# Two layer norms and a projection spread over a round of top-p attention, and a shorter way to settle ties

## The edit

The layer norms, the rectifier and the projection to Wh are done pair by pair. During round 2, VectorE runs `norm_1`, `norm_2` and `rectify` for the pair two or three behind, on 128 x 256 elements; GpSimd computes the root (`scale`, a power of -0.5 and one Newton step), once ahead of `second_parts` of a pair's second tile and once ahead of the next pair's `target`; TensorE and ScalarE add `flip`, `wh` and, for the last two pairs, `dst`. h is added to Z by a product with the identity in round 1. A third extra iteration of the loop takes the last pair through. Wh and the scores of the first fourteen pairs pass through DRAM and come back in one load each near the end of round 2. The first two tiles' masks are made before the first `exponents`.

`settle` no longer searches a tile whose border lies in the list: it marks the last kept entries with a match and replace by 2.0 and keeps these and what is larger, for both tiles of the pair. Only a tile with a list that fails, or more than eight equal values, goes through `search`, which holds the old steps for one tile. Two constants of the border's estimate change.

```diff
-FEW = 20.0
-BUMP = 2.0
+FEW = 24.0
+BUMP = 1.6
...
+        weights = [e_ring[:, 0, :], e_ring[:, 1, :], k_t[:], e_ring[:, 3, :]]
+        FAR = 256 * (NP - 2)
...
-            if g >= 2 and s == 5:
+            if 2 <= g < NP + 2 and s == 5:
                 yield ("norm", G - 2, 0)
-            if g >= 2 and s == 7:
+            if 2 <= g < NP + 2 and s == 7:
                 yield ("out", G - 2, 0)
             if g >= 2 and n == 0 and s == 9:
                 yield ("q", G - 2, 0)
+            if g >= 3 and n == 1 and s == 9:
+                yield ("flip", G - 3, 0)
+            if g >= 3 and n == 1 and s == 11:
+                yield ("wh", G - 3, 0)
+            if g >= NP + 1 and n == 1 and s == 11:
+                yield ("dst", G - 3, 0)
...
+            def load_zx(f):
+                if f == 0:
+                    sp.wait_ge(lg_full, 2 * NT)
+                    sp.wait_ge(z_store, 16 * NP)
+                else:
+                    sp.wait_ge(x2_store, 16 * f)
+                    sp.wait_ge(ln_done, f)
+                sp.dma_start(zh_in, z_dram[0, f]).then_inc(zx_load, 16)
+                sp.dma_start(x_in, x_v[:, 2 * f:2 * f + 2, :]).then_inc(zx_load, 16)
+
+            def store_x2(f):
+                sp.wait_ge(x2_ready, f + 1)
+                sp.dma_start(x2_dram[2 * f:2 * f + 2].rearrange("t p d -> p t d"), x_in).then_inc(x2_store, 16)
+
+            def store_wh(f):
+                sp.wait_ge(tp_out, ring["wh", NP + f, 0] + 1)
+                sp.dma_start(z_dram[0, f], h2_new).then_inc(wh_store, 16)
+                if f < NP - 2:
+                    sp.dma_start(q_dram[0, f, 0, :].rearrange("(j p) -> p j", p=P), ends[:, 2 * f:2 * f + 2, 1],
+                                 allow_slow_non_contiguous=True).then_inc(ends_store, 16)
...
+                    if n == 1 and g == NP + 1:
+                        sp.wait_ge(tp_full, ring["turn", tile_no(1, NP - 3, 0), 7] + 1)
+                        sp.wait_ge(ends_store, 16 * (NP - 2))
+                        sp.dma_start(d_1[:, 0:FAR].rearrange("p (g i) -> p g i", i=256),
+                                     q_dram[0, 0:NP - 2, 0, :].partition_broadcast(P)).then_inc(d_load, 16)
...
+            def scale(f, ready, done):
+                pool.wait_ge(ready, f + 1)
+                pl.tensor_tensor(ln_r[:], ln_v[:], half_minus[:], ALU.pow)
+                pl.drain()
+                pl.tensor_tensor(ln_t[:], ln_r[:], ln_r[:], ALU.mult)
+                pl.drain()
+                pl.tensor_tensor(ln_t[:], ln_t[:], ln_v[:], ALU.mult)
+                pl.drain()
+                pl.tensor_scalar(ln_t[:], ln_t[:], -0.5, 1.5, ALU.mult, ALU.add)
+                pl.drain()
+                pl.tensor_tensor(ln_r[:], ln_r[:], ln_t[:], ALU.mult).then_inc(done, 1)
...
                     shortfall(n, there[1])
+                    if n and g >= 2:
+                        scale(g - 2, spread_1, scale_1)
                     if n:
                         second_parts(there[1])
...
+            def wh_out(G):
+                use, f = ring["wh", G, 0], G % NP
+                bank = ps_tp[:, use % 2, 0:2 * D + 4].rearrange("p (j c) -> p j c", j=2)
+                act.wait_ge(tp_full, use + 1)
+                sc.copy(h2_new if f < NP - 1 else xa_nat[:, 2 * f:2 * f + 2, 0:D], bank[:, :, 0:D])
+                sc.copy(ends[:, 2 * f:2 * f + 2, :], bank[:, :, D:D + 2]).then_inc(tp_out, 1)
+
+            def dst_out(G):
+                use, f = ring["dst", G, 0], G % NP
+                act.wait_ge(tp_full, use + 1)
+                sc.copy(d_1[:, 256 * f:256 * f + 256], ps_tp[:, use % 2, 0:256]).then_inc(tp_out, 1)
...
+            def any_row_of_each():
+                v.drain()
+                for j in range(2):
+                    v.transpose(each_t[:, j, :], each[:, j, :])
+                v.drain()
+                v.tensor_reduce(each_r, each_t, AX.X, ALU.max)
+                v.drain()
+                for q in range(4):
+                    v.tensor_copy(each_4[:, :, q], each_r[32 * q:32 * q + 1, :])
+                v.drain()
+                v.tensor_reduce(flag_i[:], each_4, AX.X, ALU.max)
+                v.drain()
+                return [v.value_load(flag_i[0:1, j:j + 1], min_val=0, max_val=1) for j in range(2)]
...
             def settle(G, tiles):
-                two = slice(2 * (G % 2), 2 * (G % 2) + 2)
-                border_t, inv = hi[:, two], irho[:, two]
-                goal = tgt[:, two]
...
+                for j in range(2):
+                    v.scalar_tensor_tensor(drop[:, j, 0:TOP], sel[:, j, :], vst[:, j:j + 1], sel[:, j, :], ALU.is_le,
+                                           ALU.mult, accum_out=below[:, j:j + 1])
+                v.tensor_tensor(try_m[:], srt[:, :, 1 + TOP], vst[:], ALU.is_ge)
+                v.drain()
+                v.tensor_tensor(open_row[:, :, 2], below[:], try_t[:], ALU.is_gt)
+                v.drain()
+                v.tensor_tensor(open_row[:, :, 2], open_row[:, :, 2], try_m[:], ALU.max)
+                for j in range(2):
+                    v.max(last_kept[:, j, :], drop[:, j, 0:TOP])
+                v.drain()
+                v.tensor_reduce(each[:, :, 0], open_row[:], AX.X, ALU.max)
+                to_search = any_row_of_each()
+                for j in range(2):
+                    with v.If(to_search[j] != 0):
+                        search(G, tiles[j], j)
+                for j in range(2):
+                    v.match_replace(w_buf[:, 0:N], last_kept[:, j, :], tiles[j], 2.0)
                     v.drain()
...
+                    v.scalar_tensor_tensor(tiles[j], w_buf[:, 0:N], vst[:, j:j + 1], tiles[j], ALU.is_gt, ALU.mult)
                     v.drain()
-                    v.tensor_reduce(flag[:, 0:1], open_row[:, j, :], AX.X, ALU.max)
-                    open_tile = any_row()
-                    with v.If(open_tile != 0):
-                        take_off(tiles[j], j, tgt[:, 2 * (G % 2) + j:2 * (G % 2) + j + 1])
-                        v.memset(vst[:, j:j + 1], 0.0)
-                        v.drain()
+
+            def search(G, tile, j):
...
+            def spread(src, done):
+                v.tensor_reduce(ln_m[:], src, AX.X, ALU.add)
+                v.drain()
+                v.tensor_scalar(ln_m[:], ln_m[:], 1.0 / D, None, ALU.mult)
+                v.drain()
+                v.tensor_tensor(zh_in, src, ln_m[:].unsqueeze(2).to_broadcast([P, 2, D]), ALU.subtract)
+                v.drain()
+                for j in range(2):
+                    v.scalar_tensor_tensor(w_buf[:, N - 2 * D + D * j:N - D + D * j], zh_in[:, j, :], 1.0, zh_in[:, j, :], ALU.mult, ALU.mult,
+                                           accum_out=ln_v[:, j:j + 1])
+                v.drain()
+                v.tensor_scalar(ln_v[:], ln_v[:], 1.0 / D, LN_EPS, ALU.mult, ALU.add).then_inc(done, 1)
+
+            def norm_1(f):
+                dve.wait_ge(tp_out, ring["out", NP + f, 0] + 1)
+                dve.wait_ge(zx_load, 32 * (f + 1))
+                if f == 0:
+                    dve.wait_ge(s_gb, 32)
+                v.tensor_tensor(zh_in, zh_in, z_out[:], ALU.add)
+                v.tensor_tensor(x_in, x_in, b_sb.unsqueeze(1).to_broadcast([P, 2, D]), ALU.add)
+                v.drain()
+                spread(zh_in, spread_1)
+
+            def norm_2(f):
+                dve.wait_ge(scale_1, f + 1)
+                for j in range(2):
+                    v.scalar_tensor_tensor(zh_in[:, j, :], zh_in[:, j, :], ln_r[:, j:j + 1], g_sb, ALU.mult, ALU.mult)
+                v.drain()
+                v.tensor_tensor(x_in, x_in, zh_in, ALU.add).then_inc(x2_ready, 1)
+                v.drain()
+                spread(x_in, spread_2)
+
+            def rectify(f):
+                dve.wait_ge(scale_2, f + 1)
+                if f:
+                    dve.wait_ge(wh_store, 16 * f)
+                v.scalar_tensor_tensor(h2_new, zh_in, 0.0, ln_r[:].unsqueeze(2).to_broadcast([P, 2, D]), ALU.max, ALU.mult
+                                       ).then_inc(ln_done, 1)
 
...
+                        if n and g >= 3:
+                            norm_2(g - 3)
...
+                    if g >= NP and n:
+                        norm_2(g - 3)
+                        rectify(g - 3)
+                    if n and g == NP + 1:
+                        dve.wait_ge(d_load, 16)
+                        v.tensor_scalar(d_02[:, 0:FAR], d_1[:, 0:FAR], 0.2, None, ALU.mult)
+                    if 2 <= g < NP + 2:
                         recips(2 * (G - 2) + 1)
                     if g >= NP:
+                        if n and g < NP + 2:
+                            norm_1(g - 2)
                         continue
                     nearest(here[1])
+                    if n and g >= 3:
+                        rectify(g - 3)
                     border_value(G)
                     open_rows = any_row()
                     with v.If(open_rows != 0):
...
-
-            dve.wait_ge(s_z0, 16)
```

(132 more changed lines are left out.)

227 lines of the change are left out of this document (97 added, 130 removed).

## What the kernel has to compute

```
h = max(layernorm(x), 0)                       # 4096 x 128
Xf = Xa = h;  Z = 0
for n in range(2):                             # two rounds
    probs = softmax(Xa W1' W2' (Xa W3')')      # 4096 x 4096
    A = probs of each row cut to the largest entries whose sum first reaches 0.9 (ties by index), renormalised
    Xf = R @ Xf                                # R: adj plus the identity, rows normalised
    Xa = A @ Xa
    Z += Xf U1[n]' + Xa U2[n]'
x = x + layernorm(h + Z) * ln_g + ln_b
h = max(layernorm(x), 0)
Wh = h @ W                                     # 4096 x 128
e = leaky_relu((Wh a_src)[:, None] + (Wh a_dst)[None, :], 0.2)
out = x + softmax(where(adj > 0 or diagonal, e, -9e15)) @ Wh
```

## Where the time went without the edit

| | before |
|---|---|
| time, median of 3 runs | 2699.59 us (2698.91 to 2704.72) |
| the profiled execution's own time | 2707.6 us |
| its span in the trace | 2705.8 us |
| busy share of the span: PE, DVE, ACT, POOL | 76%, 77%, 69%, 27% |
| from 2167 to 2303 us: busy DVE, ACT, PE | 72.62, 20.97, 34.15 us of 136 |
| from 2303 to 2705 us: busy DVE, ACT, PE | 370.36, 248.16, 353.20 us of 402 |
| tiles that went through `take_off` | 5 (one in round 1, four in round 2) |
| start of `keep` to the next in round 2, no `settle` | 48.5 to 61.4 us |
| the same, with a `settle` | 88 to 101 us |

### One profiled run, no edit

How to read it: one execution, slowest core, us unless ns; L and a number is a source line. 1 busy time by engine, 2 the same in 40 slices (tenths; PEclk the granted TensorE clock), 3 DMA queues, 4 the chain that set the end, 5 groups by cost and what they waited for, 6 DMA issues and landing times.

```text
span 2705.8 us, 43495 instructions
## 1 busy us (share of the span) xinstructions
PE 2050.1 (76%) x15432; PEld 1789.2 (66%) x15432; DVE 2088.5 (77%) x3633; ACT 1864.6 (69%) x2902; POOL 718.9 (27%) x1363
## 2 busy tenths in 40 slices
PE   3569999998769994487864884885888905699988
PEld 1258877887658882276743774774777903689888
DVE  3598888888898812987798878878877254999996
ACT  3687887888657735998855896887798302566665
POOL 0143333334223201332343324333332000111110
PEclk9789999999989996699877997998899957899999
DMA  3012222232212340022211221221222352545542
GB/s 89 35 36 90 94 93 87 86 96 82 85 53 85 101 135 21 3 83 67 67 49 51 70 80 51 67 80 55 67 65 81 98 159 64 190 174 194 190 174 75
DMA packets 68043, 238.32 MB, mean 88 GB/s; under 512 B 6864, under 2 KB 44240, under 8 KB 47312
## 3 DMA queue, kind: packets, MB, share of 16 engines
q1 hardware_dynamic: 66640, 234.22, 26.1%
q10 hardware_dynamic: 1152, 1.05, 0.2%
HBM read 220.69 MB, written 14.55 MB: 87 GB/s over the span
## 4 chain that ended last, share of the span: by engine, by line
PE 32%; ACT 21%; DVE 21%; issue 11%; DVEq 9%; ACTq 4%; DMA 1%; SPq 1%; POOL 0%; POOLq 0%
PE ps_lg L1319 5%; PE ps_tp L1358 5%; DVE e_ring L1238 5%; ACT unread L680 4%; PE ps_r L1383 4%; PE ps_r L1368 4%; DVEq L1248 4%; PE ps_a L1368 4%; ACT e_ring L647 4%; PE ps_a L1383 4%; ACT at_ring L752 2%; DVEq L1044 2%; ACTq L732 2%; DVE w_buf L1113 2%; DVE xf_nat L1229 2%
## 5 line engine op out<-in xcount | busy, mean ns | idle before, releaser
L752 ACT COPY at_ring<-ps_tp 128x512 f32<-128x512 f32 x512 | 288.3, 579 | 344.7 <-PE ps_tp L1358 340.7
L1319 PE MATMUL ps_lg<-k_t,q_cur 64*128 64x512 f32 x1024 | 289.8, 689 | 270.3 <-DVE e_ring L989 254.8
L680 ACT ACTIVATE unread<-e_ring,minus,rate 128x4096 uint8<-128x4096 f32 x108 | 410.8, 3804 | 4.8 <-issue 0.3
L1358 PE MATMUL ps_tp<-ident,e_ring 128*128 128x128 f32 x1728 | 281.4, 288 | 108.5 <-ACT at_ring L752 108.5
L1319 PEld LDWEIGHTS ps_lg<-k_t,q_cur 64*128 64x128 f32 x1024 | 98.1, 206 | 374.1 <-DVE e_ring L989 256.5
L1057 DVE MAX8 cand<-w_buf 128x8 f32<-128x256 f32 x1024 | 340.1, 415 | 0.1
L1050 DVE SCALAR_TENSOR_TENSOR w_buf<-e_ring,hi 128x4096 f32<-128x4096 f32 x54 | 242.2, 4485 | 121.9 <-ACT hi L743 114.6
L989 DVE TENSOR_SCALAR_CACHE_REDUCE e_ring<-ps_lg 128x2048 f32<-128x2048 f32 x108 | 247.5, 2292 | 110.0 <-PE ps_lg L1319 103.9
L1358 PEld LDWEIGHTS ps_tp<-ident,e_ring 128*128 128x128 f32 x1728 | 206.2, 147 | 180.9 <-ACT at_ring L752 142.4
L1151 DVE SCALAR_TENSOR_TENSOR e_ring<-e_ring,vst 128x4096 f32<-128x4096 f32 x54 | 240.3, 4483 | 69.5 <-issue 69.5
L499 POOL TENSOR_SCALAR tgt<-zrow 128x1 f32<-128x1 f32 x64 | 107.4, 1678 | 698.2 <-ACT e_ring L647 572.3
(11 more groups left out here) (322 smaller groups left out, 4814.8 us busy)
## 6 DMA issues: line engine op xcount, KB each, us to landing
adj_ring<-in_adjt SPq DMA_DIRECT2D x128, 1024.0 KB, 5.1
adj_ring<-in_adj SPq DMA_DIRECT2D x16, 2048.0 KB, 7.7
e_ring<-in_adj SPq DMA_DIRECT2D x16, 2048.0 KB, 7.9
q_cur<-q_scratch SPq DMA_DIRECT2D x64, 64.0 KB, 2.7
z_scratch<-z_out SPq DMA_DIRECT2D x32, 128.0 KB, 3.6
e_ring<-z_scratch SPq DMA_DIRECT2D x2, 2048.0 KB, 16.6
x_scratch<-h_nat SPq DMA_DIRECT2D x1, 2048.0 KB, 8.6
x_scratch<-e_ring SPq DMA_DIRECT2D x1, 2048.0 KB, 13.9
```

What stands on the lines that cost most here:

```text
L680: sc.activation(unread[:], exps_of(T), (ACT.Relu, ACT.Sign)[kind], bias=minus1[:], scale=rate[:, k:k + 1], accum_out=sums[:, k, kind:kind ...
L752: sc.copy(at_ring[:, i % 4, :], ps_tp[:, use % 2, :]).then_inc(tp_out, 1)
L1319: mm = t_.matmul(ps_lg[:, u, 512 * c:512 * c + 512], q_cur[rows, g % 2, P * j:P * j + P], k_t[rows, col:col + 512], start=True, stop=True)
L1358: mm = t_.transpose(bank[:, P * i:P * i + P], exps_of(T)[:, P * blk:P * blk + P], ident[:])
```

## Timing with the edit

New time over old: 0.968, so faster.

The changed kernel takes 2611.99 us (median of 4, 2608.91 to 2622.12) against 2699.25 us: ratio 0.968, 95% interval 0.9655 to 0.9705. That is 87 us less; the forecast was 2580 us, 2545 to 2625 us. The profiled execution took 2622.12 us, with a span of 2620.3 us; it is the slowest of its four.

A forecast was written before the change was run, and what follows sets the result against it. The prediction took the stretch to lie wholly on the path and VectorE to bind in the settled pairs; 2699.6 - 118 - 75 + 56 + 18 = 2581 us, given as 2580 us, range 2545 to 2625 us.

The forecast's parts named there:

- The stretch between round 2 and the last stage: Last projection to first exponents, 136.9 us: only the last pair's chain, about 20 us, stays; about 118 us goes.
- The settled pairs: Five settles of 40.0 us, taken for ties of one tile each, fall to about 25 us: about 75 us goes.
- The norms' price: Round 2: about 7 us VectorE work per pair, mostly inside border waits; 2 us for eight pairs, 8 for five: 56 us.
- the ends of the rounds and for jumps: Start and end of the rounds and longer jumps over the settle body: 18 us added.
- The way to end slower: Norms wholly on VectorE's path, root waited for (144 us), five failed lists searched and marked (100 us): 2826 us; slower 0.05.

## Review

### Why the prediction held, and which of its terms did not

The kernel was forecast at 2580 us (2545 to 2625) and took 2612 us: the sense and the range held. Of the 87 us, the larger part came from the new settle of tied rows and the two constants of the border's estimate: with these alone in the old kernel, norms left whole at the end, the time fell by 63 us (ratio 0.9766). The main cause in it is the two constants. Alone in the old kernel they took 35.6 us (ratio 0.9868), because one pair of round 1, whose list of candidates had missed the border and was searched for 40 us, no longer misses it, and round 1 ended 36.8 us sooner; with only the old constants put back, the changed kernel lost 43.5 us. The new form of the settle adds 27.5 us. Moving the norms and the projection into round 2 adds 24 us on top of both, and gave 32 us when done without them: it took 93 us from the stretch between round 2 and the last stage and gave most of it back in the rounds.

- *The stretch between round 2 and the last stage, forecast at 118 us less.* That nearly all of this stretch goes was right; that nothing but the last pair's chain of 20 us stays was not. From TensorE's last product to the first exponents it went from 141.1 to 48.4 us, 93 us. The chain itself, from the last projection on, took 22.2 us, close to the forecast. What was missed lies ahead of it: VectorE waited 25.0 us for the broadcast load of the scores before it made the reciprocal that the last tile needs, and the last projection began 26.2 us behind the last product, not 4.2 us. With that wait moved behind the norms, the stretch fell by only 10.1 us, to 38.3 us, as VectorE then waited 5.1 us for a store of Wh and 9.5 us for the first edges, which remain.
- *The settled pairs, forecast at 75 us less, five ties at 15 us.* This step failed in its reason, though 63 us came out. Only three of the five were ties; each went from 40 us to 24 to 28 us. One was still searched, for a failed list or more than eight equal values: it went from 40 to 53.8 us. The fifth was a list that missed the border, and the constants removed it. The forecast quoted the two constants and gave them no term. That was luck: with the old constants the changed kernel takes 2655.5 us, outside the forecast range.
- *The norms' price, forecast at 56 us in round 2 and 18 us for the ends of the rounds and for jumps.* Against the kernel with the settle part alone, round 2 grew by 60.0 us and round 1 by up to 13.7 us (other executions of the same round 1 give 1.5 to 5 us). The sum was near, the make-up not. The forecast put most of the work into VectorE's waits for the border. They did shrink, from 87.1 to 22.0 us against the same kernel, but other waits grew: VectorE had 69.7 us more to do in round 2 and lost 27.7 us of idle time, so more than half lengthened the round. The last 18 us stood behind VectorE's last pair, as a backlog of TensorE. Over round 2 TensorE waited 18.4 us for adjacency slabs, because the store of Wh, which has to wait for a late product, was issued ahead of their loads on the same queue. With those two swapped, round 2 fell by 19.0 us.
- *The way to end slower*, norms wholly on VectorE's path with GpSimd's root waited for, and searches on top of the marks. Only the last three pairs waited for the root, 8.0 us in all. A search on top of the marks happened to one pair, for 14 us.

The terms missed by 25 us (stretch) and 12 us (settle part); the price in the rounds came to 69 us (93 and 63 us less, 87 us measured) where 74 us were forecast. Together that is 32 us, the distance from 2580 to 2612 us.

### What to carry to other kernels

When a constant steers how often a rare, slow branch is taken, give it a term of its own: read from the trace how often and why the branch runs, and not only what a run of it costs. When work moves from the end of a kernel into its loop, look through each queue and each engine's order for a wait that now stands ahead of something older: one wait placed before a reciprocal cost 10 us here, one store placed before two loads 19 us. And a stage that one engine's rows say is absorbed may come back at the end as another engine's backlog, so measure a stage by its last product, not by the engine that was loaded.

### What the runs showed of the hardware

The place where VectorE jumps over an `if` whose body is not taken was not free and not constant. In the changed kernel it stood idle ahead of `keep` for 1.2 us in some pairs and 3.4 to 6.6 us in most others. The sum over the `keep`s on `e_ring`, with "issue" as the cause, in the pages of the kernel with the constants alone and of the one with the new, longer settle as well:

```profile
L1151 DVE SCALAR_TENSOR_TENSOR e_ring<-e_ring,vst 128x4096 f32<-128x4096 f32 x54 | 240.2, 4482 | 69.6 <-issue 69.6
```

```profile
L1190 DVE SCALAR_TENSOR_TENSOR e_ring<-e_ring,vst 128x4096 f32<-128x4096 f32 x54 | 240.3, 4484 | 99.9 <-issue 99.6
```

Thirty microseconds more of idle time came with the longer body, 26 us of it in round 1 (37.5 to 63.5 us), where the body is never entered. Round 1 ended only 3.4 us later, less than single traces bear, so a price in time is not shown.

A small GpSimd operation can last as long as a VectorE pass beside it. The root's power on 128x2 elements took 0.69 us at the least and, once in 32 times, 4.94 us:

```profile
L597 POOL TENSOR_TENSOR ln_r<-ln_v,half_minus x32: 689/718/4941, 1220.7 to 2206.5; 128x2 f32<-128x2 f32 x32
```

The long one, in the timeline, beside VectorE's pass:

```profile
2066.50 4.48 DVE L1130 SCALAR_TENSOR_TENSOR w_buf<-e_ring,hi 128x4096 f32<-128x4096 f32 x1 [0.19 <-ACT hi L815]
...
2066.62 4.94 POOL L597 TENSOR_TENSOR ln_r<-ln_v,half_minus 128x2 f32<-128x2 f32 x1
```

The Trainium skill, page "SBUF — State Buffer", section "SBUF: two separate sides", says that VectorE operations with two SBUF inputs and GpSimd operations that read SBUF hold a shared pair of ports one at a time, for a whole instruction. The trace agrees: the power began 0.12 us behind the start of a pass with two inputs and ended 0.58 us behind the pass's end. The step that uses this root began at 2076.5 us without a wait, so it did not hold VectorE up.

The scores of each pair are stored as single 4-byte elements; packets under 512 B rose from 6864 to 11376. Near the end, from 2165.9 us on, the loads of the next pair's Z and x waited 10.4 us for a store of x that was issued right behind such a store. The Trainium skill, page "DMA: Bandwidth & Descriptors", section "Specifications", names 512 B as the least transfer for full rate. No run here takes the small store away, so its part in that wait stays open.
